# Attention sums and values issued as one run per tile, with two small steps and the up-weight preparation placed elsewhere in the engines' lists

### What is the reference?

```python
x = x + tanh(g_xattn[0]) * attention16(layernorm(x), ctx, mask)      # 16 heads of 8, softmax over 154 rows
x = x + tanh(g_ffn[0])   * moe(layernorm(x))                         # 8 experts, top 2, silu(x @ W1[e]) @ W2[e]
x = x + tanh(g_xattn[1]) * cos_attention(layernorm(x), ctx)          # K_hat = cos((ctx @ Wk + bk) @ Wr + br)
x = x + tanh(g_ffn[1])   * fp8_gemm(layernorm(x))                    # 128 x 128
```

### What does the change do?

In TensorE's list, the sums of tile 0's first two units (`as as:0:1`) move from ahead of the turning of its second pair of maxima to behind its last scores, where all its sums and values then run together. In tile 1, `sc:1:4` and the turned norm `xn1_t` come ahead of all values and sums, instead of between the first two units and the rest. `cen` moves from behind `proj` to the place that the first two sums had; it is written to a free quarter of another PSUM bank, and waits for other things. VectorE's `scales` moves behind tile 1's last row maximum. ScalarE prepares the last quarter of the up weights (`w_up:0:3`) ahead of tile 1's exponentials instead of after the second of them, and copies `cen` after the first quarter of the up weights.

```diff
--- before.py
+++ after.py
@@ -213,7 +213,7 @@
 
         ps = stack.enter_context(nc.psum_tensor("ps", [P, 8, 512], F32))
         ROWB, VB, V1B, SCB, QB, AVB, TB, UPB, DOWNB = 0, 6, 6, 4, (5, 7), (6, 3), 7, 0, (7, 6)
-        KB, XB, WQB, CENB, CTXB = 6, 5, 4, 2, 5
+        KB, XB, WQB, CTXB = 6, 5, 4, 5
         KC_AT, Z_AT = slice(P, P + T), slice(P + T, P + 2 * T)
         QFRONTB, QBACKB = (4, 4), (3, 7)
         K_PLAIN, K_LOW = range(2)
@@ -235,6 +235,9 @@
 
         def turn_place(s, k):
             return ps[:, TURNB[s], P * k:P * k + P]
+
+        def centred_place():
+            return ps[:, AVB[0], 2 * P:3 * P]
 
         def q_place(s):
             return ps[:, QB[s], 2 * P:3 * P]
@@ -302,9 +305,9 @@
             "tensor": listed("""
                 warm:7:9 kx x_t fill:7:2 wq fill:7:2 k_cp fill:7:6 q q:1 vx fill:0:1 rb q_t kc v1 row q_t:1
                 row:0:1 z row:0:2 max row:0:3 sc sc:0:1 row:1
-                as as:0:1 max:0:1 row:1:1 row:1:2 sc:0:2 row:1:3 max:1 sc:0:3 sc:0:4
-                as:0:2 as:0:3 av as:0:4 av:0:1 av:0:2 av:0:3 av:0:4 max:1:1 sc:1 sc:1:1
-                proj cen sc:1:2 sc:1:3 av:1 as:1 av:1:1 as:1:1 xn1_t sc:1:4 av:1:2 as:1:2 av:1:3 as:1:3 av:1:4 as:1:4
+                cen max:0:1 row:1:1 row:1:2 sc:0:2 row:1:3 max:1 sc:0:3 sc:0:4
+                as as:0:1 as:0:2 as:0:3 av as:0:4 av:0:1 av:0:2 av:0:3 av:0:4 max:1:1 sc:1 sc:1:1
+                proj sc:1:2 sc:1:3 sc:1:4 xn1_t av:1 as:1 av:1:1 as:1:1 av:1:2 as:1:2 av:1:3 as:1:3 av:1:4 as:1:4
                 up up:0:1 wqk
                 proj:1 gate up:0:2 down up:0:3 xn1_t:1 down:0:1 gate:1 up:1 down:0:2 down:0:3 up:1:1 up:1:2 x2_t
                 down:1 s1 up:1:3 down:1:1 down:1:2 down:1:3 p1_t x2_t:1 o1 s1:1 warm:7:4 p1_t:1 warm:7:1 o1:1 xq
@@ -313,14 +316,14 @@
             "vector": listed("""
                 norm0 k_lo mask rq k_back k_f k_f:0:1 q_lo k_f:0:2 k_f:0:3 q_lo:1 q_back k_b:0:0 row
                 row:0:1 max vr row:0:2
-                scales row:0:3 row:1 max:0:1 row:1:1 row:1:2 max:1 row:1:3 attn max:1:1 proj norm1 xn1 xn1_t w_fp8
+                row:0:3 row:1 max:0:1 row:1:1 row:1:2 max:1 row:1:3 scales attn max:1:1 proj norm1 xn1 xn1_t w_fp8
                 attn:1 proj:1 norm1:1 gate xn1:1 pick xn1_t:1 down down:0:1 down:0:2 gate:1 down:0:3 pick:1 norm2
                 down:1 s1 down:1:1 down:1:2 down:1:3 norm2:1 p1_t o1 s1:1 norm3 sum:1 p1_r:1 xn3 p1_t:1 peak o1:1 norm3:1
                 xq_e xq_w xn3:1 xq peak:1 xq_e:1 xq_w:1 xq:1 yb x4 yb:1 x4:1
                 """),
             "scalar": listed("""
-                idents k_hi x_t wq k_front q_hi q_hi:1 q_front kc q_both:1 vhi z gates v1 sc sc:0:1 w_up w_up:0:1
-                sc:0:2 sc:0:3 sc:0:4 w_up:0:2 sc:1 sc:1:1 w_up:0:3 cen sc:1:2 sc:1:3 xn1_t sc:1:4 khat up up:0:1 wqk
+                idents k_hi x_t wq k_front q_hi q_hi:1 q_front kc q_both:1 vhi z gates v1 sc sc:0:1 w_up cen w_up:0:1
+                sc:0:2 sc:0:3 sc:0:4 w_up:0:2 w_up:0:3 sc:1 sc:1:1 sc:1:2 sc:1:3 xn1_t sc:1:4 khat up up:0:1 wqk
                 gate up:0:2 xn1_t:1 up:0:3 up:1 gate:1 up:1:1 x2_t up:1:2 up:1:3 s1 p1_t x2_t:1 s1:1 p1_t:1 xu
                 xq xu:1 xq:1 ys ys:1
                 """),
@@ -523,7 +526,7 @@
 
             def centred_weights(*_):
                 act.wait_ge(wqc_mm, 1)
-                nc.scalar.activation(wq_c[:, :], ps[:, CENB, 0:P], ACT.Copy).then_inc(wqc_set, 1)
+                nc.scalar.activation(wq_c[:, :], centred_place(), ACT.Copy).then_inc(wqc_set, 1)
 
             def up_weights(_, u):
 
@@ -1013,8 +1016,9 @@
 
                 pe.wait_ge(rest_in, 16)
                 pe.wait_ge(centre_set, 1)
-                pe.wait_ge(max_done[ST - 1], NG)
-                nc.tensor.matmul(ps[:, CENB, 0:P], w_r("wq1"), centre[:, :], start=True, stop=True
+                pe.wait_ge(v1_copied, 1)
+                pe.wait_ge(v_ready, 2)
+                nc.tensor.matmul(centred_place(), w_r("wq1"), centre[:, :], start=True, stop=True
                                  ).then_inc(wqc_mm, 1)
 
             def row_masks(s, g):
@@ -1129,6 +1133,7 @@
                 if u == 0:
                     pe.wait_ge(v1_copied, 1)
                     pe.wait_ge(v_ready, 2)
+                    pe.wait_ge(wqc_set, 1)
                     pe.wait_ge(pool_zeros, 2)
 
                 def columns_of(j):
```

### What does the profiler show before the change?

The page is one execution under the profiler, slowest core; times in us unless marked ns, Lnnn a source line. Parts: engine busy times, 40 slices in busy tenths (PEclk is TensorE's granted clock), DMA queues, the critical chain, the costliest instruction groups (busy, mean ns, idle before and its releaser), DMA issues.

```text
span 52.4 us, 1511 instructions; the slowest of 8 cores (51.5 to 52.4 us)
## 1 busy us (share of the span) xinstructions
PE 46.8 (89%) x555; PEld 34.5 (66%) x555; DVE 36.6 (70%) x125; ACT 29.4 (56%) x70; POOL 25.9 (50%) x56
## 2 busy tenths in 40 slices
PE   4999999999999999999999999999999795997400
PEld 2335977966557677886799999999998542633000
DVE  2925568997999818543883788598967777976740
ACT  0760566694997692997997361338296505315300
POOL 4994589807988899563482400000860134263200
PEclk9999999999999999999999999999999999999995
DMA  0299789999400000000000000000000000000011
GB/s 0 49 297 172 186 240 330 313 325 352 175 17 0 0 0 13 6 6 0 13 0 0 0 0 0 0 13 0 0 6 0 0 0 0 0 0 0 0 50 50
DMA packets 1735, 3.42 MB, mean 65 GB/s; under 512 B 192, under 2 KB 1344, under 8 KB 1472
## 3 DMA queue, kind: packets, MB, share of 16 engines
q1 hardware_dynamic: 1440, 3.12, 19.8%
q10 hardware_dynamic: 288, 0.22, 1.7%
HBM read 3.20 MB, written 0.13 MB: 64 GB/s over the span
## 4 chain that ended last, share of the span: by engine, by line
PE 78%; DVE 11%; issue 3%; ACT 2%; POOL 1%; DVEq 0%
PE ps L1199 12%; PE ps L1105 9%; PE ps L1255 8%; PE ps L1052 5%; PE ps L1087 4%; PE ps L1181 4%; PE ps L1055 3%; PE ps L1183 3%; PE ps L1182 3%; PE ps L1092 3%; DVE acc L835 3%; PE ps L1264 2%; PE ps L1071 1%; DVE x L872 1%; PE ps L944 1%
## 5 line engine op out<-in xcount | busy, mean ns | idle before, releaser
L385 POOL TENSOR_TENSOR rstd<-mv,half_neg 128x1 f32<-128x1 f32 (+1 forms) x7 | 4.1, 583 | 14.8 <-DVE mv L677 14.7
L1255 PE MATMUL ps<-const-float32-0.0 128*128 128x512 bf16 x26 | 8.3, 465 | 0.8 <-PEq L1337 0.8
L1199 PE MATMUL ps<-w_sb,h_sb 128*128 128x128 f32 x64 | 8.4, 279 | 0.0
L1199 PEld LDWEIGHTS ps<-w_sb,h_sb 128*128 128x128 f32 x64 | 7.6, 192 | 0.2 <-issue 0.2
L578 ACT ACTIVATE probs<-ps 128x512 f32<-128x512 f32 x10 | 5.6, 599 | 2.1 <-PE ps L1092 1.8
L759 DVE TENSOR_REDUCE neg_max<-ps 128x4 f16<-128x616 f32 x8 | 6.1, 794 | 0.1
L835 DVE SCALAR_TENSOR_TENSOR acc<-ps,wx,acc 128x128 f32<-128x128 f32 x14 | 4.9, 351 | 1.6 <-PE ps L1199 1.1
L603 ACT ACTIVATE h_sb<-ps 128x512 f32<-128x512 f32 x8 | 4.7, 592 | 2.2 <-PE ps L1183 2.1
L1181 PE MATMUL ps<-xn_hi,w_hi 128*128 128x128 f16 x32 | 5.7, 219 | 0.0
L1182 PE MATMUL ps<-xn_lo,w_hi 128*128 128x128 f16 x32 | 5.7, 219 | 0.0
L1183 PE MATMUL ps<-xn_hi,w_lo 128*128 128x128 f16 x32 | 5.7, 219 | 0.0
(11 more groups left out here) (209 smaller groups left out, 111.9 us busy)
## 6 DMA issues: line engine op xcount, KB each, us to landing
w_sb<-w SPq DMA_DIRECT2D x2, 1024.0 KB, 10.2
rest_sb<-w_rest SPq DMA_DIRECT2D x1, 263.5 KB, 6.1
ctxw_sb<-w_ctx SPq DMA_DIRECT2D x1, 193.0 KB, 5.7
mask_sb<-mask SPq DMA_DIRECT2D x1, 154.0 KB, 4.3
ctx_wk_sb<-ctx_wk ACTq DMA_DIRECT2D x1, 147.5 KB, 3.8
x_sb<-x SPq DMA_DIRECT2D x1, 128.0 KB, 3.6
out<-x SPq DMA_DIRECT2D x2, 64.0 KB, 1.5
wq<-w_q ACTq DMA_DIRECT2D x1, 64.0 KB, 4.5
```

Of the source, the lines that this page charges most:

```text
L1199: last = nc.tensor.matmul(down_place(s, e), h_sb[:, s, 2 * e + c, :], w2_sb[:, 2 * e + c, :], start=(c == 0), stop=(c == 1))
L1255: nc.tensor.matmul(bank(idle), zero.broadcast_to([P, P]), zero.broadcast_to([P, 4 * P]), start=True, stop=True)
```

### How long did it take before?

| | before |
|---|---|
| time, median of 3 runs | 54.0 us (53.71 to 54.15) |
| profiled execution, its own time | 54.18 us |
| span of its slowest core (all: 51.5 to 52.4) | 52.4 us |
| TensorE matmul busy | 46.8 us (89%) |
| VectorE busy | 36.6 us (70%) |
| ScalarE busy | 29.4 us (56%) |
| GpSimd busy | 25.9 us (50%) |
| share of TensorE in the chain that ended last | 78% |

### What was expected?

The prediction took TensorE to bound the kernel: 0.6 us of waits removed less 0.5 added gives at least 0.1 us, perhaps 0.3 with ScalarE free earlier; it took 0.2, so 53.8 us, range 53.2 to 54.3.

### Faster or slower?

New time over old: 1.0064, so slower.

The changed kernel takes 54.43 us (median of 20 runs) against 54.02 us for the kernel before in the same comparison: ratio 1.0064, 95% interval 1.0048 to 1.0081. By the ratio it is 0.35 us slower (0.26 to 0.44), where 0.2 us faster was forecast. Ratios leave out executions in the chip's slower state, such as one of 58.7 us before, and so does a median that one of them would move by 0.1 us.

The account below looks back on a forecast made before the run.

Parts of the forecast that it names:

- TensorE sets the end, and the change can only remove or add short waits: Whole kernel: waits chain through TensorE alone from 11 to 28 us; no matmul is taken away, only short waits change.
- Removed: 0.39 us in tile 0's values and sums: Tile 0's rows at 14.28 and 18.30 hold 0.12 and 0.27 us of waits for exponentials, which the change removes.
- the prediction's price of 28 ns each: Cost per sum or value without waits, from the last 48 taking 1.35 us; used to price waits in other rows.
- Removed: 0.11 us in tile 1's first 32 values and sums: The row of 32 at 22.83 would take 0.90 us unhindered; 0.11 us is waits for exponentials, removed.
- Removed: 0.1 us at the turning of the maxima, by the scales: Without scales ahead, VectorE's row maximum starts up to 0.5 us earlier; turning the maxima stops holding TensorE, some 0.1 us.
- The centred product only moves: TensorE's centred product changes place in the list; no time was added or removed for it in the sum.
- Added: 0.25 us for the fifth unit's scores: Tile 1: nothing fills time between scores, so the fifth unit's wait for the third's exponential, about 0.25 us, an estimate.
- Added: another 0.25 us for the turned norm: Tile 1: TensorE reaches the turning near 23.1, the normalized tile is ready perhaps at 23.4; about 0.25 us more wait.
- The last weight quarter costs little: ScalarE's last weight quarter, about 1.05 us, ends just as tile 1's first scores come, so it costs little.
- ScalarE is free earlier, for the table load and the first SiLU: ScalarE being free earlier for these perhaps raises the gain from at least 0.1 to 0.3 us.
- Strongest way to the other side: both waits of tile 1 double, 54.4 us: TensorE reaches tile 1's last scores and turning before other engines deliver; waits double, kernel 0.4 us later; slower: chance 0.12.

### Why was the prediction wrong: a filler moved out of a wait was counted as free, a new wait was left out, and the wait that carries the loss was priced at half?

The prediction set 0.6 us of removed waits against 0.5 us of added ones, added 0.1 us for a ScalarE that is free earlier, and forecast 53.8 us. The kernel took 54.43 us against 54.02 us, ratio 1.0064 (1.0048 to 1.0081).

**The main cause.** In tile 1 the change puts the fifth unit's scores and the turned norm ahead of all values and sums. Between the fourth unit's scores and these two steps TensorE then has nothing to do, and both inputs come late: the third unit's exponential lets the scores start 0.46 us after the fourth unit's are through, and the normalized tile is ready only 0.09 us before its turning starts. The stage from tile 0's projection to the first up matmul takes 5.10 us in place of 4.70 on every core. Putting back this order alone gave 4.69 us and a kernel of 53.98 us, ratio to the kernel before 0.9984 (0.9961 to 1.0007), so the order accounts for all of the loss.

**Where the sum failed.** By TensorE's rows the change removed 0.49 us of waits and added 0.87 us, a loss of 0.38 us where a gain of 0.2 us was forecast. Of these 0.58 us, 0.22 are the centred product, whose move was put at nothing; 0.19 are a wait for a row maximum that the sum left out; 0.12 are waits in the values and sums that were priced too high (0.50 us, measured 0.38); and 0.10 were expected of ScalarE and didn't come. Two other terms take 0.05 us off again. One is the turning of the maxima (0.10, measured 0.11). The other is the two waits added in tile 1, 0.50 us together by the prediction and 0.46 by the rows, and that this sum is near is luck: the first is 0.46 instead of 0.25, and the second adds nothing to it. So the largest miss of the sum is in tile 0's part of the change, which the prediction's terms make 0.49 us faster. Run alone it shortened the two stages by 0.06 us, and the kernel took 53.99 us, ratio 1.0001 (0.9977 to 1.0024).

**Point by point.**

- *TensorE sets the end, and the change can only remove or add short waits.* Right. Behind the touched stages tile 1's projection comes 1.93 us after the first up matmul in both kernels, and TensorE's waits account for the 0.35 us: 0.34 + 0.11 + 0.04 us removed, 0.19 + 0.22 + 0.46 us added, +0.38 us by the rows named below.
- *Removed: 0.39 us in tile 0's values and sums.* Nearly right: 0.57 + 2.00 us became 2.23 us, 0.34 us less. The second row had been read as 53 products with 1.76 us, cut off by the end of a window; the whole row is 64 products with 2.00 us, and at the prediction's price of 28 ns each it holds 0.20 us of waits and not 0.27, which gives 0.32 in all.
- *Removed: 0.11 us in tile 1's first 32 values and sums.* Wrong: this was no wait for exponentials. Before, the two exponentials were done at 22.08 us and the 32 started only at 22.76. The 80 in one run take 2.32 us, against 1.01 + 1.35 = 2.36 us in two parts. What the rest of the 0.11 us is wasn't tested; the step from one kind of matmul to another, which the new order has too, would fit.
- *Removed: 0.1 us at the turning of the maxima, by the scales.* Right for the turning, which went from 0.22 to 0.11 us. Left out was what comes next: the row scores after it now wait for the row maximum (0.13 us of issue and 0.42 in place of 0.36), 0.19 us given back. Tile 0's stage got 0.26 us of waits back and holds the centred product (0.22 us) in addition, so it went from 9.31 to 9.26 us.
- *The centred product only moves.* Wrong: this step failed. In its place behind the projection it filled a wait. The third unit's scores start 0.50 us after the projection with it and without it, as their PSUM bank is freed by the first unit's exponential, whose start they follow by 0.74 us in both (21.00 to 21.74 before, 20.45 to 21.19 after). Moving it out gave nothing back, so 0.22 us of wait came in its place. With tile 0's part of the change alone, which moves this product too, the later stage stayed at 4.69 us.
- *Added: 0.25 us for the fifth unit's scores.* Right in kind, wrong in size: this term failed too, and it carries the loss. The prediction named an exponential (0.54 us) less a unit of scores (0.44), which is 0.10, and put 0.25 as an estimate. The trace has the whole way round: the third unit's scores start at 21.19 us, its exponential starts 0.64 us later and takes 0.60, and 0.14 us after its end the fifth unit's scores start in the same bank, at 22.57. That is 1.38 us for two units, in which TensorE has 2 x 0.44 = 0.88 us of scores; the round before it, from the first unit's scores at 19.81 us to the third's at 21.19, is as long. So 0.50 us are open in every round, not 0.25, unless other work fills them. The projection (0.28) fills part of the first; nothing fills the second, and 0.46 us of it are the wait before the fifth unit's scores.
- *Added: another 0.25 us for the turned norm.* Wrong as a term of a sum. The two waits lie over each other: they are alternatives, not parts. With a third PSUM bank, so that the fifth unit's scores waited for no exponential, TensorE stood 0.41 us longer before the turning, and the stage took 5.06 us in place of 5.10. With the turning moved behind two units but the two banks kept, it took 5.10. With both it took 4.65 (the kernel 54.20 us, ratio 1.0012, 0.9982 to 1.0042, as the later turning costs 0.13 us behind the stage). Nor is the norm ready 0.26 us earlier, as the prediction had it (23.4 us for 23.66): counted from the first turning of maxima it is ready at 11.73 us before and at 11.69 us after.
- *The last weight quarter costs little.* Right: it ends at 20.25 us, before the first exponential of tile 1 starts at 20.45. But the new order needs it: with the quarter alone put back the stage took 5.74 us and the kernel 55.0 us, ratio 1.0195 (1.0140 to 1.0249), as the third exponential then starts behind it.
- *ScalarE is free earlier, for the table load and the first SiLU.* It was, and it gained nothing: the load (1.28 us) starts 1.43 us ahead of the first up matmul in place of 0.61 us, and behind the cosines ScalarE then idles 0.59 us until the first up matmuls are through. Tile 1's projection starts 1.93 us after the first up matmul in both kernels.
- *Strongest way to the other side: both waits of tile 1 double, 54.4 us.* The time came, but not in this way, so that it fits is luck. Together the two waits were 0.46 us, no more than the 0.50 that the forecast already held; the rest came from the terms named above.

TensorE does not help itself past such a wait: the values and sums of the first two units, whose exponentials were done at 21.54 us, stood two steps behind in its list and started at 23.47 us. The Trainium skill, "TensorE: Matmul & The Clock Gate", section "Step-by-step: what each phase is for", says that only weight loads are pulled ahead and matmuls keep program order; in the order of the matmuls the trace agrees.

For the table load, the Trainium skill's "ScalarE: Activation LUTs", section "What ACT_TABLE_LOAD costs", gives about 1283 ns, and the trace has 1.28 us.

### What carries over to other kernels?

Before you move work that stands between two steps of a buffer ring (buffers filled in turn), look at the interval from one fill of a buffer to the next (here 1.38 us, of which TensorE's scores are 0.88), and see what fills the rest. When a wait is to be removed, ask what the same engine meets next: if a second input comes at nearly the same time, removing either wait alone shows nothing, and only the two together show what both cost (here 0.04, 0.00 and 0.45 us). A small step counts as saved only if it didn't stand in a wait: the 0.22 us of the centred product did. And a time priced from a row is right only if the window holds the whole row.

### What did the runs show of the hardware that was not expected?

The stages repeat far better than the whole: on the eight cores of the changed kernel 9.25 to 9.26 and 5.10 to 5.11 us, while the point where the first of them starts varies from 10.63 to 11.43 us within one execution. A change of 0.05 us could be read from a single trace by differences of starts, where ten or more runs of the whole left an interval of 0.2% to either side, 0.1 us. It needs all cores: one core of one kernel had a stage 0.08 us longer than its seven others (4.77 against 4.68 to 4.69 us).
